# Two mixture-of-experts layers: float32 matmuls on 32-column tiles in place of split fp32r ones, with the weighted sum over experts kept in PSUM

## The chip, the cores and the metric

The kernel runs on one core of one Trainium2 chip. The time is the device time of one execution in microseconds (us); lower is better. A core has five engines with instruction streams of their own: TensorE (PE) for matmuls, with its weight loads (PEld) beside them, VectorE (DVE), ScalarE (ACT), GpSimd (POOL), and SyncE (SP), which here only issues DMAs. They meet through semaphores. TensorE writes only to PSUM, 8 banks of 128 partitions x 512 float32 values.

## What is computed

Four residual layers on x of 2 x 1024 tokens with 128 features: attention A, experts, attention B, experts. The change concerns the two expert layers, which share their weights:

```python
def _ffn(x, w1, w2, w3):
    return jax.nn.silu(x @ w1.T) * (x @ w3.T) @ w2.T
...
shared = jnp.zeros_like(xf)
for i in range(sw1.shape[0]):                  # 2 shared experts
    shared = shared + _ffn(xf, sw1[i], sw2[i], sw3[i])
logits = xf @ router_w.T + expert_bias         # 8 routed experts
rw, sel = jax.lax.top_k(logits, TOPK)          # TOPK = 2
rw = jax.nn.softmax(rw, axis=-1)
combine = jnp.einsum('tk,tke->te', rw, jax.nn.one_hot(sel, E))
...
acc = acc + cw[:, None] * _ffn(xf, e1, e2, e3) # for every expert, cw its column of combine
```

xf is the layernormed input, the hidden width is 256. Every expert is computed for every token and weighted with its column of `combine` (zero for most tokens). All of it is float32.

## The kernel before

Features lie on the partitions and the 2048 tokens on the free axis, in four slices t of C = 512. `experts` runs over NX = 10 experts (two shared, then eight routed). For each expert and slice, TensorE does `up(i, w)` twice, for the halves hh of the hidden width: banks hh and 2 + hh get x @ w1 and x @ w3. ScalarE takes silu of bank hh into `sl` (L879), VectorE multiplies by bank 2 + hh into `G` (`gate`, L903). Then `down(i, first, n)` contracts both halves with w2 into bank 4 + n % 2.

A float32 value is kept as two fp32r values, high and low, and every product as three matmuls: high x low, low x high, high x high (L831 to L833, L845 to L847). Hence `layernorm_transposed` writes xh (L125) and xl (`low`, L85); GpSimd splits each expert's weights into wh and wl (`split`, L748, L750); ScalarE rounds G to Gh (L883) and VectorE takes Gl = G - Gh (L907). The result of `down` is multiplied by the routing weights `cw` on VectorE (`weigh`, L917, into `tmp`) and added to `acc` on GpSimd (L813). At the end TensorE transposes acc (L871) and VectorE adds it to X (L991).

`cw` is one expert's routing weights, spread over all partitions: the combine matrix is transposed on TensorE at n == 6 of the first pair of experts, copied to `cT` (L980), stored to DRAM, and loaded expert by expert as a 1 MB broadcast (L794); for the shared experts it is filled with ones. The router runs on VectorE in nineteen steps `route(s)` between the gates. Weights and `cw` have two buffers each.

The order on TensorE is written by hand: `up` 0 to 2, the router's matmuls (L855, L856), then for every n `up(2n+3)`, `up(2n+4)`, `down(n)`. An `up(w)` waits for the gate of w - 2, which frees its banks. Experts go in pairs; the three middle pairs are a hardware loop. Each layer and each layernorm is a `Block`; all engines meet at its end.

The first attention layer holds float32 matmuls in the form that the change uses. In `values`, four matmuls with weights of 32 columns write the four quarters of bank 7's partitions, each with its own stream of probabilities (GR = 32; L589):

```python
for i in range(HG):
    u = G * HG + i
    ins = nc.tensor.matmul(PS[GR * i:GR * (i + 1), 7, off:C], Va[:, u, kt, :],
                           PT[(2 * n + i // 2) % NPB][:, i % 2, off:C], start=kt == 0, stop=chunk_end(n))
ins.then_inc(pv_done, 1)
```

There are 96 such steps in the kernel, half of them with all 512 columns. L1259, in the second attention layer, is a plain float32 matmul of 128x128 weights on 128 columns.

Of the kernel before, what the change touches and what calls it, by code (L numbers as in the profile page):

```python
# [4 lines left out]
P = 128  # L5
B, S, E = 2, 1024, 128
N = B * S
# [10 lines left out]
C = 512  # L18
# [47 lines left out]
def layernorm_transposed(nc, tag, X, xh, xl, ident, PS, meanwhile=None, nrm=None):  # L66
# [4 lines left out]
    with ExitStack() as c:  # L71
# [16 lines left out]
        def _(dve):  # L88
# [612 lines left out]
def experts(nc, tag, X, xh, xl, PS, d, ident, cw_dram):  # L701

    WC = 3 * HID
    with ExitStack() as c:
        sb = lambda n, s, t: c.enter_context(nc.sbuf_tensor(f"{tag}_{n}", s, t))  # L710
        sem = lambda n: c.enter_context(nc.semaphore(f"{tag}_{n}"))
        raw = [sb(f"raw{j}", [P, WC], f32) for j in range(2)]
        wh = [sb(f"wh{j}", [P, WC], f32r) for j in range(2)]
        wl = [sb(f"wl{j}", [P, WC], f32r) for j in range(2)]
        cw = [sb(f"cw{j}", [P, N], f32) for j in range(2)]
        sl = [sb(f"sl{i}", [P, C], f32) for i in range(4)]
        G = [sb(f"G{i}", [P, C], f32) for i in range(4)]
        Gh = [sb(f"Gh{i}", [P, C], f32r) for i in range(4)]
        Gl = [sb(f"Gl{i}", [P, C], f32r) for i in range(4)]
        tmp = [sb(f"tmp{i}", [P, C], f32) for i in range(2)]  # L720
        acc = sb("acc", [P, N], f32)
        h_ready, silu_ready, g_ready, gh_ready, gl_ready, y_ready, tmp_ready, acc_ready, w_hi, w_ready, tr, held = (
            sem(n) for n in ("h_ready", "silu_ready", "g_ready", "gh_ready", "gl_ready", "y_ready", "tmp_ready",
                             "acc_ready", "w_hi", "w_ready", "tr", "held"))
        w_ld = [sem(f"w_ld{j}") for j in range(2)]
        cw_ld = [sem(f"cw_ld{j}") for j in range(2)]
        NI = NX // 2

        rw = sb("rw", [P, NE], f32)
        rwp = sb("rwp", [P, 2 * NE], f32r)  # L730
        rwh, rwl = rwp[:, 0:NE], rwp[:, NE:2 * NE]
# [7 lines left out]
        r_ld, r_split, logits, low_logits, routed, exp_ready, cmb_tr, cT_ready, cw_st = (  # L739
            sem(n) for n in ("r_ld", "r_split", "logits", "low_logits", "routed", "exp_ready", "cmb_tr", "cT_ready", "cw_st"))  # L740
# [3 lines left out]

        def split(pool, e, i, j):
            pool.wait_ge(w_ld[j], 16 * (i + 1))
            hold(pool, held)
            nc.gpsimd.tensor_copy(wh[j][:, :], raw[j][:, :]).then_inc(w_hi, 1)  # L748
            pool.wait_ge(w_hi, e + 1)
            nc.gpsimd.tensor_tensor(wl[j][:, :], raw[j][:, :], wh[j][:, :], ALU.subtract).then_inc(w_ready, 1)  # L750

        def prepare(block):
            @block.sync
            def _(sp):
                for j in range(2):
                    sp.dma_start(raw[j][:, :], d["f_w"][j]).then_inc(w_ld[j], 16)
                sp.dma_start(rw[:, :], d["router"]).then_inc(r_ld, 16)
                sp.dma_start(bias[:, :], d["ebias"].broadcast_to([P, NE])).then_inc(r_ld, 16)
                sp.dma_start(rank[:, :], d["rank"].broadcast_to([P, NE])).then_inc(r_ld, 16)

            @block.gpsimd
            def _(pool):
                split(pool, 0, 0, 0)
                pool.wait_ge(r_ld, 48)
                nc.gpsimd.tensor_copy(rwh, rw[:, :]).then_inc(r_split, 1)
                pool.wait_ge(r_split, 1)
                nc.gpsimd.tensor_tensor(rwl, rw[:, :], rwh, ALU.subtract).then_inc(r_split, 1)
                split(pool, 1, 0, 1)

        layernorm_transposed(nc, f"{tag}_ln", X, xh, xl, ident, PS, prepare)  # L770
        block = c.enter_context(nc.Block())

        def each_pair(eng, body):
            body(0, True, False)
# [5 lines left out]
        def _(sp):  # L780
            def body(i, first, last):
                if last:
                    return
# [665 lines left out]
```

## Time and profile before

| | |
|---|---|
| time, median of 3 runs | 1689.46 us (1686.12 to 1691.74) |
| profiled execution | 1689.69 us, its span 1687.8 us |
| TensorE busy | 1514.8 us, 90% |
| VectorE busy | 1360.0 us, 81% |
| ScalarE busy | 982.4 us, 58% |
| GpSimd busy | 522.8 us, 31% |
| TensorE's granted clock, mean | 0.955 of full speed |
| first expert layer, first matmul to last add into X | 393.24 to 583.57 us |
| second expert layer, the same | 1487.16 to 1682.14 us |

A busy share is an average over stages with different limits. PE spans are modelled at their ends and overlap, since matmuls are pipelined, so the distance between starts tells the pace and not the length of one. Full clock is 2.4 GHz, the lower level of the granted clock 1.2 GHz.

### The profile page before, as it was taken

The numbers are of one execution on the slowest core, as the hardware profiler recorded it, in microseconds if no ns is written. First come the engines' busy times: TensorE is split into PE (matmuls) and PEld (weight loads), VectorE is DVE, ScalarE is ACT, GpSimd is POOL, SyncE is SP. The second block draws the span as 40 slices with busy tenths as digits, with TensorE's granted clock in tenths as the row PEclk, the third lists the DMA queues.
The fourth block names the chain that finished last, engine by engine and source line by source line (L and its number), as shares of the span: only waits on it lengthen the run. The fifth ranks groups of instructions, "written<-read, shape, count | busy, mean of one in ns | idle before, by whom it ended". The sixth has DMA issues, their size and how long they took to land. (4 is left out here: it accounts for less than half of the span.)

```text
span 1687.8 us, 26397 instructions
## 1 busy us (share of the span) xinstructions
PE 1514.8 (90%) x8338; PEld 1206.9 (72%) x8338; DVE 1360.0 (81%) x2220; ACT 982.4 (58%) x1690; POOL 522.8 (31%) x485
## 2 busy tenths in 40 slices
PE   4289999977799786999999999999999999787997
PEld 3145556546688554888888888888888888665886
DVE  6287777636798835999999999999999999766886
ACT  2045555554355344777777777777777777443553
POOL 4402211122354432233332233332233330013543
PEclk9599999997999987999999999999999999888999
DMA  3600100000344364343223343223343223003374
GB/s 108 183 1 22 36 20 20 1 20 11 61 88 89 79 238 106 76 88 83 54 50 86 76 87 80 56 51 79 83 87 77 56 54 75 20 10 70 78 84 60
DMA packets 81001, 113.82 MB, mean 67 GB/s; under 512 B 6834, under 2 KB 59058, under 8 KB 80819
## 3 DMA queue, kind: packets, MB, share of 16 engines
q1 hardware_dynamic: 80082, 109.98, 29.1%
q10 hardware_dynamic: 864, 3.15, 0.6%
q8 instruction: 31, 0.51, 0.1%
q14 instruction: 24, 0.19, 0.0%
HBM read 46.86 MB, written 15.86 MB: 37 GB/s over the span
## 5 line engine op out<-in xcount | busy, mean ns | idle before, releaser
L242 ACT ACTIVATE ab_PTh<-PS 128x512 fp32r<-128x512 f32 x512 | 278.7, 596 | 213.5 <-PE PS L196 213.5
L248 DVE TENSOR_TENSOR ab_PTl<-PS,ab_PTh 128x512 fp32r<-128x512 f32 x512 | 329.4, 685 | 30.1 <-ACT ab_PTh L242 19.6
L222 DVE TENSOR_REDUCE ab_nmax<-PS 128x1 f32<-128x1024 f32 x256 | 311.0, 1215 | 30.7 <-PE PS L184 30.7
L228 ACT ACTIVATE ab_probs<-PS,ab_nmax 128x1024 f32<-128x1024 f32 x256 | 286.7, 1120 | 2.6 <-DVE ab_nmax L222 2.6
L196 PE MATMUL PS<-ident,ab_probs 128*128 128x128 f32 x2048 | 266.5, 273 | 0.1
L196 PEld LDWEIGHTS PS<-ident,ab_probs 128*128 128x128 f32 x2048 | 237.6, 141 | 27.9 <-issue 1.1
L182 PE MATMUL PS<-ab_K,ab_QS 128*128 128x512 f32 x512 | 224.0, 438 | 13.3 <-PEq L1130 12.4
L659 DVE TENSOR_REDUCE pa_NMP<-PS 128x4 f32<-128x512 f32 x288 | 176.4, 683 | 64.9 <-PE PS L539 64.2
L184 PE MATMUL PS<-ab_K,ab_QS 128*128 128x512 f32 x512 | 202.3, 395 | 0.0
L213 PE MATMUL PS<-ab_PTl,ab_V 128*128 128x512 f32 x512 | 201.9, 394 | 0.0
L213 PE MATMUL PS<-ab_PTh,ab_V 128*128 128x512 f32 x512 | 200.5, 392 | 0.8 <-ACT ab_OT L258 0.8
L1097 POOL TENSOR_TENSOR ab_T<-ab_T 128x1024 f32<-128x1024 f32 x32 | 78.8, 2464 | 391.3 <-DVE ab_T L1085 391.3
L630 ACT ACTIVATE ca_PT<-PS 128x1024 f32<-128x1024 f32 (+1 forms) x192 | 149.0, 810 | 83.4 <-PE PS L570 81.7
L879 ACT ACTIVATE e_sl<-PS 128x512 f32<-128x512 f32 x160 | 95.8, 598 | 161.2 <-PE PS L833 161.2
L903 DVE TENSOR_TENSOR e_G<-e_sl,PS 128x512 f32<-128x512 f32 x160 | 109.1, 682 | 54.9 <-ACT e_sl L879 53.9
L831 PE MATMUL PS<-xl,e_wh 128*128 128x512 f32 x320 | 130.9, 409 | 24.9 <-DVE e_G L903 19.1
L907 DVE TENSOR_TENSOR e_Gl<-e_G,e_Gh 128x512 fp32r<-128x512 f32 x160 | 144.7, 904 | 0.2
L813 POOL TENSOR_TENSOR e_acc<-e_acc,e_tmp 128x512 f32<-128x512 f32 x72 | 94.4, 1312 | 138.0 <-DVE e_tmp L917 135.6
L643 POOL TENSOR_SCALAR_AFFINE_SELECT ca_PT<-ca_PT 128x256 f32<-128x256 f32 x128 | 52.0, 407 | 256.8 <-ACT ca_PT L630 254.3
L832 PE MATMUL PS<-xh,e_wl 128*128 128x512 f32 x320 | 128.2, 401 | 0.0
L833 PE MATMUL PS<-xh,e_wh 128*128 128x512 f32 x320 | 128.0, 400 | 0.0
L182 PEld LDWEIGHTS PS<-ab_K,ab_QS 128*128 128x128 f32 x512 | 97.7, 191 | 25.0 <-issue 12.8
(188 smaller groups left out, 2668.8 us busy)
## 6 DMA issues: line engine op xcount, KB each, us to landing
e_cw<-cw SPq DMA_DIRECT2D x16, 1024.0 KB, 16.2
ab_K<-ab_rh SPq DMA_DIRECT2D x64, 256.0 KB, 5.0
ab_K<-ab_T SPq DMA_DIRECT2D x64, 256.0 KB, 5.1
ab_QS<-ab_rh SPq DMA_DIRECT2D x32, 256.0 KB, 3.0
ab_QS<-ab_T SPq DMA_DIRECT2D x32, 256.0 KB, 3.7
ab_VS<-v_b SPq DMA_DIRECT2D x16, 512.0 KB, 4.2
e_raw<-in_f_w SPq DMA_DIRECT2D x20, 384.0 KB, 16.2
v_b<-ab_probs SPq DMA_DIRECT2D x8, 512.0 KB, 2.6
```

Source lines behind the costliest of these rows:

```text
L182: ins = nc.tensor.matmul(out, q, K1[j][:, h * C:h * C + n], start=True, stop=causal and not last)
L184: ins = nc.tensor.matmul(out, q, K2[j][:, h * C:h * C + n], start=False, stop=True)
L196: ins = nc.tensor.transpose(PS[:, TB[m % PL0], (kt - a) * P:(kt - a + 1) * P], prob[k % 2][:, kt * P:(kt + 1) * P], ident[:, :])
L213: ins = nc.tensor.matmul(PS[0:vm, 6, q0:C], V[j][:, kt, :], part[:, kt, q0:C], start=kt == 0 and part is PTh[g], stop=kt == nk - 1 and par ...
L222: nc.vector.tensor_reduce(nmax[:, k % 4:k % 4 + 1], src, AX.X, ALU.max, negate=True).then_inc(A.max_ready, 1)
L228: nc.scalar.activation(prob[k % 2][:, 0:w], flat(bank(k))[:, 0:w], ACT.Exp, bias=nmax[:, k % 4:k % 4 + 1], scale=1.0, **kw).then_inc(A.p_r ...
L242: nc.scalar.activation(part(k, PTh, a, b), src(m, a, b), ACT.Copy).then_inc(A.ph_ready, 1)
L248: nc.vector.tensor_tensor(part(k, PTl, a, b), src(m, a, b), part(k, PTh, a, b), ALU.subtract).then_inc(A.pl_ready, 1)
L630: nc.scalar.activation(PT[t % NPB][:, :, off:C], PS[:, bk:bk + 2, off:C], ACT.Exp).then_inc(p_ready, 1)
L659: nc.vector.tensor_reduce(NMP[G % 2][:, :, qt, kt:kt + 1], o4, AX.X, ALU.max, negate=True).then_inc(m_free, 1)
L831: nc.tensor.matmul(PS[:, bk, :], wh[j][:, cs], xl[:, x], start=True, stop=False)
L907: nc.vector.tensor_tensor(Gl[w % 4][:, :], G[w % 4][:, :], Gh[w % 4][:, :], ALU.subtract).then_inc(gl_ready, 1)
```

## The change

Both expert layers are rewritten, and the layernorm ahead of them.

- xh, xl and all high and low parts are gone; the layernorm writes one float32 `xn`. The matmuls are float32, each cut into four of 32 output columns, which write the four 32-partition quarters of a bank.
- All ten experts' weights have buffers of their own, loaded from the layernorm on; so have all eight `cw`, loaded one behind the other once `cT` is there. The shared experts have no `cw`.
- GpSimd multiplies G by `cw` into `GW` ahead of `down`. `down` of all ten experts accumulates in the four banks 4 to 7, one for each slice: start at expert 0, stop at expert 9. `tmp` and `acc` are gone.
- At the end ScalarE copies the four banks into Y, TensorE transposes, VectorE adds to X.
- `up` runs four ahead of `down` in place of three; G and GW have eight buffers. The transpose of the combine matrix stands before `up(14)`, in bank 0, and `up(14)` waits for its copy. The router's matmuls stand behind `up(1)`. The loops are unrolled.

```diff
-                if a % 4 == 3 and a > 4:
+                if xl is not None and a % 4 == 3 and a > 4:
                     low(dve, a // 4 - 1)
-            low(dve, 3)
+            if xl is not None:
+                low(dve, 3)
...
-def experts(nc, tag, X, xh, xl, PS, d, ident, cw_dram):
+def experts(nc, tag, X, PS, d, ident, cw_dram):
+    NW, NQ = 8 * NX, 4 * NX
+    SH = 2
+    AHEAD, GBUF = 4, 8
...
+        TURN = 14
...
-                for j in range(2):
-                    sp.dma_start(raw[j][:, :], d["f_w"][j]).then_inc(w_ld[j], 16)
+                sp.dma_start(W[:, 0, :], d["f_w"][0]).then_inc(w_ld[0], 16)
                 sp.dma_start(rw[:, :], d["router"]).then_inc(r_ld, 16)
                 sp.dma_start(bias[:, :], d["ebias"].broadcast_to([P, NE])).then_inc(r_ld, 16)
                 sp.dma_start(rank[:, :], d["rank"].broadcast_to([P, NE])).then_inc(r_ld, 16)
...
+                for i in range(1, NX):
+                    sp.dma_start(W[:, i, :], d["f_w"][i]).then_inc(w_ld[i], 16)
+
+        layernorm_transposed(nc, f"{tag}_ln", X, xn, None, ident, PS, prepare)
...
         @block.sync
         def _(sp):
...
+            sp.wait_ge(cT_ready, 1)
+            sp.dma_start(cw_dram.rearrange("t e p -> (t e) p"), cT[:, :]).then_inc(cw_st, 16)
+            sp.wait_ge(cw_st, 16)
+            for i in range(NE):
+                sp.dma_start(cw[:, i, :].rearrange("p (t q) -> p t q", q=P),
+                             cw_dram[:, i, :].unsqueeze(0).broadcast_to([P, NT, P])).then_inc(cw_ld[i], 16)
 
         @block.gpsimd
         def _(pool):
...
+            for w in range(8 * SH, NW):
+                x, t = w // 8, (w // 2) % 4
+                if w % 8 == 0:
+                    pool.wait_ge(cw_ld[x - SH], 16)
+                if w >= 8 * SH + GBUF:
+                    pool.wait_ge(y_done, (w - GBUF) // 2 + 1)
+                pool.wait_ge(g_ready, w + 1)
+                nc.gpsimd.tensor_tensor(GW[w % GBUF][:, :], G[w % GBUF][:, :], cw[:, x - SH, t * C:(t + 1) * C],
+                                        ALU.mult).then_inc(gw_ready, 1)
...
+            def up(w):
+
+                x, t, hh = w // 8, (w // 2) % 4, w % 2
                 if w % 8 == 0:
+                    pe.wait_ge(w_ld[x], 16)
+                if w >= 2:
+                    pe.wait_ge(g_ready, w - 1)
+                if w == TURN:
+                    pe.wait_ge(routed, CMB + 1)
+                    nc.tensor.transpose(PS[:, hh, 0:P], flat(cmb), ident[:, :]).then_inc(cmb_tr, 1)
+                    pe.wait_ge(cT_ready, 1)
                 for bk, col in ((hh, hh * P), (2 + hh, HID + hh * P)):
-                    cs = slice(col, col + P)
-                    nc.tensor.matmul(PS[:, bk, :], wh[j][:, cs], xl[:, x], start=True, stop=False)
-                    nc.tensor.matmul(PS[:, bk, :], wl[j][:, cs], xh[:, x], start=False, stop=False)
-                    ins = nc.tensor.matmul(PS[:, bk, :], wh[j][:, cs], xh[:, x], start=False, stop=True)
+                    for q in range(0, P, GR):
+                        ins = nc.tensor.matmul(PS[q:q + GR, bk, :], W[:, x, col + q:col + q + GR],
+                                               xn[:, t * C:(t + 1) * C], start=True, stop=True)
                 ins.then_inc(h_ready, 1)
...
+            def down(n):
+
+                x, t = n // 4, n % 4
+                if x < SH:
+                    pe.wait_ge(g_ready, 2 * n + 2)
+                else:
+                    pe.wait_ge(gw_ready, 2 * (n - 4 * SH) + 2)
+                if n == 0:
+                    pe.wait_ge(routed, 1)
                 for hh in range(2):
...
+                    src = (G if x < SH else GW)[(2 * n + hh) % GBUF]
+                    for q in range(0, P, GR):
+                        col = 2 * HID + hh * P + q
+                        ins = nc.tensor.matmul(PS[q:q + GR, 4 + t, :], W[:, x, col:col + GR], src[:, :],
+                                               start=x == 0 and hh == 0, stop=x == NX - 1 and hh == 1)
+                ins.then_inc(y_done, 1)
+
+            up(0)
+            up(1)
+            pe.wait_ge(r_ld, 48)
             for t in range(NT):
...
+                ins = nc.tensor.matmul(PS[:, 6, t * NE:(t + 1) * NE], xn[:, t * P:(t + 1) * P], rw[:, :],
+                                       start=True, stop=True)
             ins.then_inc(logits, 1)
...
+            for w in range(2, AHEAD):
+                up(w)
+            for n in range(NQ):
+                for w in (2 * n + AHEAD, 2 * n + AHEAD + 1):
+                    if w < NW:
+                        up(w)
+                down(n)
+            for t in range(4):
+                pe.wait_ge(y_out, t + 1)
+                for a in range(4):
+                    col = t * C + a * P
+                    ins = nc.tensor.transpose(PS[:, t, a * P:(a + 1) * P], Y[:, col:col + P], ident[:, :])
+                ins.then_inc(tr, 1)
...
+            for w in range(NW):
+                act.wait_ge(h_ready, w + 1)
+                if w >= 4:
+                    act.wait_ge(g_ready, w - 3)
                 nc.scalar.activation(sl[w % 4][:, :], PS[:, w % 2, :], ACT.Silu).then_inc(silu_ready, 1)
...
+            for t in range(4):
+                act.wait_ge(y_done, 4 * (NX - 1) + t + 1)
+                nc.scalar.activation(Y[:, t * C:(t + 1) * C], PS[:, 4 + t, :], ACT.Copy).then_inc(y_out, 1)
...
+            for w in range(NW):
+                gate(w)
+                if 1 <= w <= 5:
+                    for s in range(3 * w - 3, min(3 * w, DIF + 1)):
+                        route(s)
+                if w in (7, 8):
+                    for s in range(13 + 3 * (w - 7), 16 + 3 * (w - 7)):
+                        route(s)
+                if w == TURN - 2:
+                    dve.wait_ge(cmb_tr, 1)
+                    nc.vector.tensor_copy(cT[:, :], PS[:, TURN % 2, 0:P]).then_inc(cT_ready, 1)
+            for t in range(4):
+                dve.wait_ge(tr, t + 1)
+                x = flat(X[:, 4 * t:4 * t + 4, :])
+                nc.vector.tensor_tensor(x, x, PS[:, t, :], ALU.add)
```

## Rows read from the trace of the kernel before

**Rows 1.** The page: busy us, share of the span, instructions.
```profile
PE 1514.8 (90%) x8338; PEld 1206.9 (72%) x8338; DVE 1360.0 (81%) x2220; ACT 982.4 (58%) x1690; POOL 522.8 (31%) x485
```

**Rows 2.** Windows, the expert layers: us, busy (x) by engine, clock, DMA share, GB/s.
```profile
393.24:583.57 190.33, 175.54 (x769) 142.32 (x769) 151.51 (x225) 93.87 (x164) 78.78 (x58) 0.97 0.31 61
1487.16:1682.14 194.98, 179.16 (x769) 145.36 (x769) 148.18 (x225) 93.71 (x164) 78.43 (x58) 0.94 0.40 60
```

**Rows 3.** Windows, stretches of the first expert layer and its layernorm.
```profile
376.00:380.00 4.00, 0.00 (x0) 0.00 (x0) 3.93 (x20) 1.23 (x1) 1.03 (x2) 0.66 0.59 199
...
393.00:398.00 5.00, 4.76 (x12) 3.77 (x13) 0.69 (x1) 1.88 (x2) 3.55 (x2) 0.52 0.28 82
...
454.00:461.00 7.00, 5.30 (x15) 3.92 (x16) 6.33 (x8) 2.24 (x4) 5.62 (x4) 0.63 0.71 125
461.00:576.00 115.00, 114.18 (x502) 93.67 (x500) 101.91 (x141) 62.95 (x113) 56.27 (x41) 1.00 0.38 78
```

**Rows 4.** Timeline (start, length in us), first matmuls of two `down`, one period apart.
```profile
566.86 0.39 PE L845 MATMUL PS<-e_Gl,e_wh 128*128 128x512 f32 x1
...
570.93 0.39 PE L845 MATMUL PS<-e_Gl,e_wh 128*128 128x512 f32 x1
```

**Rows 5.** Waits of TensorE, first expert layer: us in total, times, longest us.
```profile
PE PS L831 <- DVE e_G L903: 10.0, 3, 8.4
...
PE PS L845 <- DVE e_Gl L907: 1.4, 1, 1.4
```

**Rows 6.** Timeline, TensorE and its weight loads, a burst of narrow float32 matmuls.
```profile
264.66 3.64 PE L589 MATMUL PS<-ca_PT,pa_Va 128*32 128x512 f32 x32
268.23 0.62 PE L570 MATMUL PS<-ca_QX,pa_KZ 128*128 128x384 f32 x2
...
265.11 0.13 PEld L589 LDWEIGHTS PS<-ca_PT,pa_Va 128*32 128x32 f32 x4 [0.30 <-ACT ca_PT L630]
...
267.26 0.13 PEld L589 LDWEIGHTS PS<-ca_PT,pa_Va 128*32 128x32 f32 x4 [0.30 <-issue]
```

**Rows 7.** Group of L589 by form (busy us, mean ns); timeline, plain float32 matmuls.
```profile
L589 PE MATMUL PS<-ca_PT,pa_Va 128*32 128x512 f32 x384 | 46.2, 598 | 0.0
...
728.27 1.05 PE L1259 MATMUL PS<-ab_Wo,ab_OT 128*128 x8
```

**Rows 8.** Groups by line, first expert layer: busy us, mean ns | idle before, releaser.
```profile
L903 DVE TENSOR_TENSOR e_G<-e_sl,PS 128x512 f32<-128x512 f32 x80 | 54.5, 681 | 23.4 <-ACT e_sl L879 23.0
...
L879 ACT ACTIVATE e_sl<-PS 128x512 f32<-128x512 f32 x80 | 47.9, 598 | 78.3 <-PE PS L833 78.3
L813 POOL TENSOR_TENSOR e_acc<-e_acc,e_tmp 128x512 f32<-128x512 f32 x36 | 47.5, 1320 | 69.2 <-DVE e_tmp L917 66.8 <-DMA e_raw<-in_f_w 2.4
```

**Rows 9.** Timeline, from the copy of cT to the landed `cw` and weights.
```profile
436.19 0.28 DVE L980 COPY e_cT<-PS 128x128 f32<-128x128 f32 x1
...
438.05 0.38 SPq L794 DMA_DIRECT2D e_cw<-cw  x1
...
438.49 5.37 SPq L787 DMA_DIRECT2D e_raw<-in_f_w  x1
...
454.36 0.69 DVE L917 TENSOR_TENSOR e_tmp<-PS,e_cw 128x512 f32<-128x512 f32 x1 [10.45 <-DMA e_cw<-cw]
...
455.30 0.82 POOL L748 CAST e_wh<-e_raw 128x768 fp32r<-128x768 f32 x1 [13.13 <-DMA e_raw<-in_f_w]
```

**Rows 10.** Groups by line: the low parts of the layernorm's output.
```profile
L85 DVE TENSOR_TENSOR xl<-PS,xh 128x512 fp32r<-128x512 f32 x5 | 3.4, 688 | 0.9 <-ACT xh L125 0.9
```

**Rows 11.** Timeline, the first of the router's matmuls and the matmul behind them.
```profile
399.58 0.17 PE L855 MATMUL PS<-e_rwp,xl 128*128 128x16 f32 x1
...
403.07 0.48 PE L831 MATMUL PS<-xl,e_wh 128*128 128x512 f32 x1
```

**Rows 12.** Timeline, the last matmul of the layer and the adds into X.
```profile
577.88 0.39 PE L847 MATMUL PS<-e_Gh,e_wh 128*128 128x512 f32 x1
...
581.09 2.48 DVE L991 TENSOR_TENSOR X<-X,PS 128x512 f32<-128x512 f32 x4 [2.09 <-PE PS L871]
```

More of the change, by code:

```diff
@@ L780, in _ @@
         def _(sp):
-            def body(i, first, last):
-                if last:
-                    return
-                for j in range(2):
-                    e = i * 2 + j
-                    sp.wait_ge(w_ready, e + 1)
-                    sp.dma_start(raw[j][:, :], d["f_w"][e + 2]).then_inc(w_ld[j], 16)
-                    if first and j == 0:
-                        sp.wait_ge(cT_ready, 1)
-                        sp.dma_start(cw_dram.rearrange("t e p -> (t e) p"), cT[:, :]).then_inc(cw_st, 16)
-                        sp.wait_ge(cw_st, 16)
-                    sp.wait_ge(tmp_ready, e * 4 + 4)
-                    sp.dma_start(cw[j][:, :].rearrange("p (t q) -> p t q", q=P),
-                                 cw_dram[:, e, :].unsqueeze(0).broadcast_to([P, NT, P])).then_inc(cw_ld[j], 16)
@@ L803, in body @@
-            def body(i, first, last):
-                for j in range(2):
-                    for t in range(4):
-                        n = i * 8 + j * 4 + t
-                        a = acc[:, t * C:(t + 1) * C]
-                        pool.wait_ge(tmp_ready, n + 1)
-                        if first and j == 0:
-                            nc.gpsimd.tensor_copy(a, tmp[t % 2][:, :]).then_inc(acc_ready, 1)
-                        else:
-                            pool.wait_ge(acc_ready, n - 3)
-                            nc.gpsimd.tensor_tensor(a, a, tmp[t % 2][:, :], ALU.add).then_inc(acc_ready, 1)
-                    if not last:
-                        split(pool, i * 2 + j + 2, i + 1, j)
@@ L857, in _ @@
             ins.then_inc(logits, 1)
-            def body(i, first, last):
-                for n in range(8):
-                    if first and n == 6:
-                        pe.wait_ge(routed, CMB + 1)
-                        nc.tensor.transpose(PS[:, 7, 0:P], flat(cmb), ident[:, :]).then_inc(cmb_tr, 1)
-                    for w in (2 * n + 3, 2 * n + 4):
-                        if not last or w < 16:
-                            up(i, w)
-                    down(i, first, n)
-            each_pair(pe, body)
@@ L869, in _ @@
-            pe.wait_ge(acc_ready, 4 * NX)
-            for t in range(NT):
-                ins = nc.tensor.transpose(PS[:, t // 4, (t % 4) * P:(t % 4 + 1) * P], acc[:, t * P:(t + 1) * P], ident[:, :])
-                if t % 4 == 3:
-                    ins.then_inc(tr, 1)
+            for w in range(2, AHEAD):
[5 more added lines that the diff above has]
+                down(n)
@@ L879, in silu @@
                 nc.scalar.activation(sl[w % 4][:, :], PS[:, w % 2, :], ACT.Silu).then_inc(silu_ready, 1)
-            def high(i, w):
-                act.wait_ge(g_ready, i * 16 + w + 1)
-                nc.scalar.activation(Gh[w % 4][:, :], G[w % 4][:, :], ACT.Copy).then_inc(gh_ready, 1)
-            silu(0, 0)
-            def body(i, first, last):
-                for w in range(16):
-                    if not last or w < 15:
-                        silu(i, w + 1)
-                    high(i, w)
-                    if first and w == 8:
-                        act.wait_ge(routed, DIF + 1)
-                        nc.scalar.activation(e, dif, ACT.Exp).then_inc(exp_ready, 1)
@@ L935, in route @@
                     dve.wait_ge(logits, 1)
[L936 to L939 removed]
+                    ins = tt(lg, PS[:, 6, 0:NT * NE].rearrange("p (t e) -> p t e", e=NE), rows(bias[:, :]), ALU.add)
                 else:
```

142 lines of the change are left out of this document (26 added, 116 removed).

## The prediction

> **What bounds the kernel now.** I read the page first: TensorE has work for 90% of the span [rows 1]. That is a mean over stages, so the windows come next. The change touches only the two expert layers, from their first matmul to their last add into X: 190.3 and 195.0 us of the span of 1687.8 us [rows 2]. In the settled part of the first layer, 461 to 576 us, TensorE is busy for 114.18 of 115 us at full granted clock [rows 3]. The first matmuls of two successive `down` start 4.07 us apart [rows 4]. Such a period holds two `up` (6 matmuls each) and one `down` (6): 18 matmuls, 4.07 / 18 = 0.226 us each. So TensorE sets the pace; VectorE, ScalarE and GpSimd (101.91, 62.95 and 56.27 us in the same window) follow it. Outside this the waits show what it loses: 10.0 us behind VectorE's gate (8.4 of them in one piece) and 1.4 us in the last `down` [rows 5]. The long piece is really a DMA: VectorE stands until `cw` has landed at 454.36 us [rows 9], and afterwards the clock is 0.63 for 7 us [rows 3], 7 x 0.37 = 2.6 us more.
>
> I rebuild the first layer from these: 40 periods x 4.07 = 162.8, router matmuls 3.5 [rows 11], half clock at the start, 5 us at 0.52 [rows 3], about 2.3 of lost work, waits 11.4, clock after the wait 2.6, end 5.7 (577.88 to 581.09 + 2.48 = 583.57 us) [rows 12]. Sum 188.3 against 190.3: 2.0 us are in small waits.
>
> **The matmuls.** Three fp32r matmuls of 512 columns over the whole array (3 x 0.226 = 0.68 us) become one set of four float32 matmuls of 32 output columns each. The kernel has this form already, in the first attention layer: L589, float32, 128x32 weights, 512 moving columns, four of them to the four quarters of one bank. Its records come two per instruction: 96 `values` steps x 4 = 384 instructions, 768 records. In the burst at 264.66 us there are 32 records, that is 16 instructions or four sets, and the next matmul of another form starts 3.57 us later [rows 6]. Inside the burst weights load four at a time, from 265.11 to 267.26 us in five steps: 0.43 us per four records, 0.86 us per set; 3.57 is 8 x 0.43 and 0.13 for getting in and out. Against the hope that a pass is cheaper for another reason: a plain float32 matmul of 128 columns also leaves two records, 8 of them in 1.05 us [rows 7]. A record is drawn about 0.16 longer than its pace (0.39 against 0.226 in [rows 4]), so (1.05 - 0.16) / 8 = 0.11 each, which for 512 columns is 0.44 a pass. Four narrow tiles together cost the same as one wide pass, not less.
>
> A layer has 80 `up` of two sets and 40 `down` of two: 240 sets. 240 x 0.86 = 206.4 us in place of 162.8. The bounds of a set: 0.853 if the 0.43 is really two clock periods per column at 2.4 GHz (204.8 us), and 0.96 if each set pays what the group's mean pays (46.2 us / 48 sets, edges of bursts included) [rows 7], 231 us. I take 0.86, since here the sets follow each other as inside a burst.
>
> **Who else could set the pace.** One period is now 6 x 0.86 = 5.16 us. VectorE does two gates, 2 x 0.68; ScalarE two silus, 2 x 0.60; GpSimd two multiplies of 128x512 by `cw`, priced as the add of the same shape in L813, 2 x 1.32 = 2.64 us [rows 8]. All fit. The loop from an `up` back to the second next one runs over silu and gate, about 0.60 + 0.68 + 0.1; between them TensorE has at least one other `up` (1.72), and a `down` as well in the settled part. With AHEAD 4 a `down` comes 10 us after its gate. The split of activations and weights, the weighing on VectorE and the sum on GpSimd go away, all from engines that were not last, so by themselves they bring nothing. The accumulation over experts in PSUM adds no matmul.
>
> **Start of a layer.** Two of the four `low` steps of the layernorm stand between the norms, one behind the last copy: about 0.69 each [rows 10], and with them goes 2.0 us of the way to the first matmul. The ten weight loads stand in SP's queue behind W of expert 0 and the router's three. While loads of this size have the queue to themselves (376 to 380 us) the engines move 199 GB/s [rows 3]: 10 x 384 KB in some 20 us from the start of the layernorm. Expert 1 is wanted 35 us after that and each further one 20.6 us later; what stands behind the loads on SP is only the cT store, wanted 55 us in. Half clock costs about what it did, 2.2 us. Router matmuls: 16 float32 ones for 32 fp32r ones, two records each, again 3.5 us [rows 11]; bounds 1.8 (if the count decides) and 4.5.
>
> **The turn of the routing weights.** Before `up(14)` TensorE transposes cmb and waits until VectorE has copied it: 0.3 + 0.3 (L980 took 0.28) [rows 9] and two hand-overs, 0.9 us, where nothing else runs on TensorE. VectorE waits for that transpose behind gate 12, and gate 13 with it; `up(15)` needs gate 13 and comes 1.7 us later, which covers it. From the end of the copy (436.47) to the landed `cw` (454.36) it was 17.9 us [rows 9]. Then GpSimd multiplies twice, 2.6: `down(8)` can start 20.6 us after the copy. TensorE has 8 `up` and 3 `down` to do before it, 11 x 1.72 = 18.9. A wait of 1.7 us is left; bounds 0 and 5 (the landing may be 3 us later with seven more loads queued behind it). The queue serves in order: the 384 KB raw load issued at 438.49, right behind `cw`, landed at 455.30, just after it [rows 9]. So the 10 us wait and its clock loss shrink to 1.7, and later `cw` loads, one per 20.6 us, keep ahead at 16.3 us each.
>
> **End of a layer.** Behind the last `down` came weigh, add, sixteen transposes and the adds into X, 5.7 us, after a 1.4 us wait. Now a ScalarE copy of the last quarter, its transposes and the last adds: the four adds of 2.48 [rows 12] start once a transpose of the first quarter is there, 0.8 us: 3.3 us.
>
> **Sum.** 206.4 + 3.5 + 2.2 + 0.9 + 1.7 + 3.3 = 218.0, and 1.0 for small waits (half of what the rebuilt layer left open): 219.0 us from first matmul to last add. First layer 219.0 - 190.3 - 2.0 = +26.7, second 219.0 - 195.0 - 2.0 = +22.0: +48.7 us. The profiled execution took 1689.7 us (1.9 outside its span), the median of the runs is 1689.5. Predicted 1738 us.
>
> **Rivals.** (A) Forecast, own range 1728 to 1752 (a set of 0.853 to 0.88, the turn's wait 0 to 5). (B) The sets don't chain: each `up` changes bank twice, which L589's bursts don't show, and each set pays the edge: 0.96, +24 us a layer, 1787. For: the mean of the group; against: inside a burst sets chain although every one has its own wait ahead of it.
> (C) The other side. The place is the set: in L589 the four tiles stream four different tiles of probabilities, here all four stream the same xn. If it were the four streams that make a pass 0.43 and not 0.23 (the pace of an fp32r matmul [rows 4]), a set would be 2 x 0.226 = 0.45. TensorE 240 x 0.41 = 98 us less a layer, but `down(8)` would then wait 20.6 - 11 x 0.90 = 10.7 us in place of 1.7 and lose 2.6 in clock as before: 87 us less, twice: 1738 - 173 = 1565. It decides from 0.76 us a set (48.7 / 480 = 0.10 below 0.86): under that the change is not slower. Against it stands the plain float32 row, one stream and still 0.44 for 512 columns. The Trainium skill (TensorE: Matmul & The Clock Gate, Part 3, Measured speedup vs the span model) says that tiles packed in this way take about one matmul's time plus some 4 ns for each tile. By that rule with one fp32r matmul as the unit this rival would come true; with a float32 pass of 0.43 as the unit it gives 2 x 0.44, A; the trace agrees with the second.
> (D) The eight `cw` loads share the DMA engines instead of going one by one: the first lands with the rest, up to 8 x 16.3 = 130 us after issue, a stall of some 110 us a layer, up to 1955. It decides once the first lands over 15 us after issue. The order seen behind `cw` speaks against it.
> (E) A stage of narrow float32 tiles alone lets the granted clock fall: at half clock +206 us a layer, 2150. In 2.4 to 3.6 us bursts beside other matmuls it doesn't fall [rows 6], and no longer stretch is in the trace.
>
> **How the numbers follow.** A 0.70, B 0.13, C 0.08, D 0.04, E 0.03, and 0.02 for a set near 0.76 that ends within 0.3%. The range from 1724 to 1788 takes in A with its unknown costs and B, and leaves out C, D, E. No change of under 0.3% (5 us) can be told in a measurement of this kernel. Faster 0.08, same 0.02, slower 0.90.
>
> **What would show it.** Right: starts of first matmuls of a `down` 5.2 us apart, TensorE at 99% of 460 to 590 us, VectorE under 40% busy there, first matmul of the layer 2 us earlier behind the layernorm, a wait of 0 to 5 us ahead of the ninth `down`, 3.3 us behind the last. Wrong: a period of 2.7 us (C) or of 5.8 (B), one long wait of tens of us for GW (D), a clock of 0.5 over the layer (E), or waits for the gate in every period, which would mean that I misjudged the loop over silu and gate.

## The result and the profile after

The changed kernel takes 1723.62 us, median of 4 runs (1720.4 to 1727.39); the kernel before, run beside it, 1688.15 us (1686.12 to 1691.74, 4 runs). The ratio is 1.0209, interval 1.0179 to 1.0238: slower, as forecast, by 35 us and not by 49. The profiled execution took 1720.4 us, its span is 1718.7 us, 30.9 us longer than the span of before. It is the fastest of the four, and the parts below are read from it: they add up to these 31 us and not to the 35 of the medians.

The page answers [rows 1]:

```profile
PE 1583.7 (92%) x10738; PEld 1053.7 (61%) x10738; DVE 1172.3 (68%) x1970; ACT 903.0 (53%) x1538; POOL 518.0 (30%) x485
```

TensorE has 68.9 us more to do, VectorE 187.7 us and ScalarE 79.4 us less. The kernel is slower although two engines were relieved so much, so the sum of their work is not what sets the end.

The windows of the two expert layers, of the first 5 us of the first and of 100 us out of its middle answer [rows 2, 3] (columns: us, busy (x) of PE, PEld, DVE, ACT, POOL, then clock, DMA share, GB/s):

```profile
386.41:601.13 214.72, 212.58 (x1969) 67.56 (x1969) 62.26 (x104) 54.08 (x88) 81.68 (x64) 1.00 0.21 44
1498.91:1712.98 214.07, 212.48 (x1969) 67.56 (x1969) 62.19 (x104) 54.07 (x88) 81.68 (x64) 1.00 0.27 46
...
386.41:391.41 5.00, 5.00 (x45) 2.52 (x45) 1.36 (x2) 2.44 (x3) 0.00 (x0) 1.00 0.34 132
460.00:560.00 100.00, 100.00 (x936) 30.29 (x932) 26.49 (x39) 22.69 (x38) 49.98 (x40) 1.00 0.24 50
```

The layers are 24.4 and 19.1 us longer than in [rows 2]. TensorE is busy for 212.6 of 214.7 us, all of it at full granted clock, the first 5 us too, where [rows 3] have 0.52. VectorE needs 62 us in place of 152, and TensorE gains nothing by it.

The timeline has the layernorm, the start, the turn of the routing weights, the first multiply by `cw` and the end (start, length in us, idle before and its releaser):

```profile
375.10 3.19 DVE L93 BATCH_NORM_STATS2 e_ln_bn<-X 128x6 f32<-128x128 f32 x16 [0.33 <-PEq L495]
...
378.73 0.17 DVE L100 TENSOR_TENSOR e_ln_st<-e_ln_st 128x16 f32<-128x16 f32 x1
...
380.89 4.20 DVE L113 TENSOR_SCALAR e_ln_nrm<-X,e_ln_st 128x128 f32<-128x128 f32 x16
...
386.41 3.64 PE L787 MATMUL PS<-e_xn,e_W 128*32 128x512 f32 x32 [0.94 <-PEq L71]
389.98 3.74 PE L812 MATMUL PS<-e_rw,e_xn 128*128 128x8 f32 x32
393.65 2.78 PE L787 MATMUL PS<-e_xn,e_W 128*32 128x512 f32 x24
...
423.34 0.29 DVE L909 COPY e_cT<-PS 128x128 f32<-128x128 f32 x1 [2.35 <-PE PS L783]
423.68 3.64 PE L787 MATMUL PS<-e_xn,e_W 128*32 128x512 f32 x32 [0.38 <-DVE e_cT L909]
...
440.76 7.47 POOL L769 TENSOR_TENSOR e_GW<-e_G,e_cw 128x512 f32<-128x512 f32 x6 [72.94 <-DMA e_cw<-cw]
443.32 1.92 PE L804 MATMUL PS<-e_GW,e_W 128*32 128x512 f32 x16 [0.55 <-POOL e_GW L769]
...
500.00 1.90 PE L804 MATMUL PS<-e_GW,e_W 128*32 128x512 f32 x16
...
505.15 1.90 PE L804 MATMUL PS<-e_GW,e_W 128*32 128x512 f32 x16
...
597.96 1.97 PE L826 MATMUL PS<-ident,e_Y 128*128 128x128 f32 x16
...
598.65 2.48 DVE L913 TENSOR_TENSOR X<-X,PS 128x512 f32<-128x512 f32 x4 [4.39 <-PE PS L826]
```

The reader sees five things.

- Two successive `down` start 5.15 us apart (500.00 and 505.15; [rows 4] had 4.07): six sets of 0.858 us.
- From the first BN_STATS to the first expert matmul it is 386.41 - 375.10 = 11.3 us. Before it was 17.3 in the first layer and 17.4 in the second.
- The first `cw` has landed at 440.76, 17.1 us behind the end of the copy (423.63), and the ninth `down` came only 0.55 us late.
- The turn costs 0.7 us between two `up` (422.97 to 423.68).
- From the last `down` to the last add it is 601.13 - 597.96 = 3.2 us.

The waits of TensorE over the first layer answer [rows 5]. Where 11.4 us stood, 1.0 is left. The first line is the wait ahead of the layer's first matmul (1.7 us before) and not in the 11.4:

```profile
PE PS L787 <- PEq L71: 0.9, 1, 0.9
PE PS L804 <- POOL e_GW L769: 0.6, 1, 0.6
PE PS L787 <- DVE e_cT L909: 0.4, 1, 0.4
```

The forecast beside this, by its own terms (us, first layer; "rest" is what the others leave of 214.72):

| term | forecast | measured |
|---|---|---|
| 240 sets | 206.4 | 206.0 |
| router matmuls | 3.5 | 3.7 |
| half clock at the start | 2.2 | 0 |
| turn | 0.9 | 0.7 |
| wait for `cw` | 1.7 | 0.6 |
| end | 3.3 | 3.2 |
| small waits, rest | 1.0 | 0.5 |
| **layer** | **219.0** | **214.7** |
| start of the layer, against before | -2.0 | -6.0 |

With the second layer (214.1; start -6.1) the parts are 24.39 + 19.09 - 5.95 - 6.08 = +31.5 against a forecast of +48.7. Of the 17.2 us between them the two starts carry 8.0, the clock 4.4, and small waits, `cw` and the turn the other 4.8.

### The profile page after: what moved, and what is told of

Same layout as the page of the kernel before. It is cut to its first block and busy times, and to the rows that moved or that the text cites. A ratio compares the mean times of both kernels' runs of the same rounds, so it can differ in the third digit from the quotient of the medians.

```text
span 1718.7 us, 30405 instructions
## 1 busy us (share of the span) xinstructions
PE 1583.7 (92%) x10738; PEld 1053.7 (61%) x10738; DVE 1172.3 (68%) x1970; ACT 903.0 (53%) x1538; POOL 518.0 (30%) x485
## 5 line engine op out<-in xcount | busy, mean ns | idle before, releaser
L787 PE MATMUL PS<-e_xn,e_W 128*32 128x512 f32 x2560 | 289.1, 592 | 2.6 <-PEq L71 1.9
L769 POOL TENSOR_TENSOR e_GW<-e_G,e_cw 128x512 f32<-128x512 f32 x128 | 163.4, 1280 | 327.5 <-DMA e_cw<-cw 181.0
L787 PEld LDWEIGHTS PS<-e_xn,e_W 128*32 128x32 f32 x2560 | 82.8, 110 | 191.1 <-issue 186.2
L804 PE MATMUL PS<-e_GW,e_W 128*32 128x512 f32 x1024 | 120.9, 592 | 0.6 <-POOL e_GW L769 0.6
L540 PE MATMUL PS<-pa_KZ,pa_QB 128*128 128x512 f32 x288 | 113.5, 433 | 2.1
```

Of the source, the lines that this page charges most:

```text
L769: nc.gpsimd.tensor_tensor(GW[w % GBUF][:, :], G[w % GBUF][:, :], cw[:, x - SH, t * C:(t + 1) * C], ALU.mult).then_inc(gw_ready, 1)
L787: ins = nc.tensor.matmul(PS[q:q + GR, bk, :], W[:, x, col + q:col + q + GR], xn[:, t * C:(t + 1) * C], start=True, stop=True)
L804: ins = nc.tensor.matmul(PS[q:q + GR, 4 + t, :], W[:, x, col:col + GR], src[:, :], start=x == 0 and hh == 0, stop=x == NX - 1 and hh == 1)
```

## The experiments

Two questions were open: what had made the layer start 4 us earlier than I counted, and what the float32 form costs apart from the rest of the change. Each run was timed against the kernel before. Beside each I give the way from the first BN_STATS to the first expert matmul ("start") and from there to the last add ("layer"), for both layers; the median of the kernel before beside a run was 1686.6 to 1688.2 us.

### 1. GpSimd's work put back into the layernorm

Nothing uses what these four instructions write. They are the split that the change took out, of the weights of two experts:

```diff
+            @block.gpsimd
+            def _(pool):
+                for j in range(2):
+                    pool.wait_ge(w_ld[j], 16)
+                    nc.gpsimd.tensor_copy(Y[:, 0:WC], W[:, j, :]).then_inc(extra, 1)
+                    pool.wait_ge(extra, 2 * j + 1)
+                    nc.gpsimd.tensor_tensor(Y[:, WC:2 * WC], W[:, j, :], Y[:, 0:WC], ALU.subtract).then_inc(extra, 1)
+                    pool.wait_ge(extra, 2 * j + 2)
```

> The changed kernel with GpSimd's work of the kernel before put back into the layernorm alone: two times a copy and a subtraction of 128x768, results unused. Theory P (GpSimd's work holds up VectorE's small instructions there): from the layernorm's first statistics to the first expert matmul 11.3 us become 14.5 to 15.5 a layer, the first matmuls run at half clock again (about 2 us a layer), in all +10 to +12 us on the changed kernel. Rival (GpSimd runs beside and the 17.3 us of before came from the low parts alone): 11.3 stays, total within 2 us of the changed kernel.

Measured: 1735.44 us (ratio 1.0297, 1.0271 to 1.0324), start 15.7 and 15.6 us in place of 11.3, layers 214.3 and 215.8. The timeline of this run:

```profile
377.72 1.82 POOL L755 TENSOR_TENSOR e_Y<-e_W,e_Y 128x768 f32<-128x768 f32 x1
377.90 1.66 DVE L100 TENSOR_TENSOR e_ln_st<-e_ln_st 128x16 f32<-128x16 f32 x1
...
382.06 5.56 DVE L113 TENSOR_SCALAR e_ln_nrm<-X,e_ln_st 128x128 f32<-128x128 f32 x16
...
389.39 3.64 PE L797 MATMUL PS<-e_xn,e_W 128*32 128x512 f32 x32 [1.24 <-PEq L71]
```

A VectorE instruction on 16 numbers per partition takes 1.66 us and ends with GpSimd's subtraction (379.54 and 379.56); in the changed kernel it takes 0.17. The sixteen norms take 5.56 us in place of 4.20. That is the mechanism: a GpSimd instruction holds up many of VectorE's until it ends, and the layernorm is a chain of short ones.

The same stretch of the kernel before, which the rows ahead of the prediction don't show:

```profile
378.88 0.82 POOL L748 CAST e_wh<-e_raw 128x768 fp32r<-128x768 f32 x1 [10.19 <-DMA e_raw<-in_f_w]
379.20 0.54 DVE L96 TENSOR_TENSOR e_ln_st<-e_ln_bn 128x16 f32<-128x16 f32 x1
...
379.79 1.81 POOL L750 TENSOR_TENSOR e_wl<-e_raw,e_wh 128x768 fp32r<-128x768 f32 x1
379.97 1.67 DVE L100 TENSOR_TENSOR e_ln_st<-e_ln_st 128x16 f32<-128x16 f32 x1
...
382.03 0.82 DVE L104 TENSOR_TENSOR e_ln_st<-e_ln_st 128x16 f32<-128x16 f32 x1
...
382.91 1.80 POOL L750 TENSOR_TENSOR e_wl<-e_raw,e_wh 128x768 fp32r<-128x768 f32 x1
383.14 0.25 DVE L107 RECIPROCAL e_ln_st<-e_ln_st 128x16 f32<-128x16 f32 x1 [0.28 <-ACT e_ln_st L122]
383.43 1.31 DVE L108 TENSOR_TENSOR e_ln_st<-e_ln_st 128x16 f32<-128x16 f32 x1
```

These rows were there to be read before the forecast. Against the changed kernel, where L96 takes 0.19 us and the other three 0.17, they are 0.35 + 1.50 + 0.65 + 1.14 = 3.6 us longer. In the second layer other instructions of the same chain are hit (L103, L108, L111 and the first norms), again 3.7 us in all. Not every instruction is held: L107 has one input, runs beside the second subtraction and takes 0.25 us as in the changed kernel. The Trainium skill (SBUF — State Buffer, SBUF: two separate sides) says that VectorE and GpSimd share one pair of ports, that whichever starts first has it for its whole instruction, and that a VectorE instruction with two SBUF inputs is among those that take it, against a GpSimd instruction that reads SBUF. By that rule L100 and L108 must stand until L750 ends, and the trace agrees: 379.97 + 1.67 = 381.64 and 379.79 + 1.81 = 381.60.

The clock was the part of the expectation that failed in the profiled execution:

```profile
389.39:394.39 5.00, 5.00 (x45) 2.53 (x45) 1.36 (x2) 2.44 (x3) 0.00 (x0) 1.00 0.02 5
```

I had taken the longer idle time of TensorE for what halves the clock at the start of a layer. Ahead of the layernorm's transposes TensorE idles 11.2 us here, 10.9 in the kernel before and 7.2 in the changed one, and the clock is full all the same. But this execution is the fastest of the four (1728.75 us): the others took 1733.3 to 1738.1 us, with a mean granted clock of 0.962 to 0.965 over the kernel where this one has 0.970. No trace of them is kept, so where their clock fell is not known.

### 2. The same delay without GpSimd

Six VectorE instructions without a use, 4.3 us, in the layernorms of the expert layers:

```diff
             ch.then(tt(t, dif, dif, ALU.mult))
+            if xl is None:
+                for _ in range(6):
+                    ch.then(tt(flat(nrm[:, 0:4, :]), flat(X[:, 0:4, :]), flat(X[:, 4:8, :]), ALU.add))
```

> The changed kernel with six VectorE additions of 128x512, about 4.2 us, in the chain of the experts' layernorm, results unused, GpSimd idle. If the length of TensorE's idle time decides on the clock at the start: layernorm to first matmul 15.5 us, half clock in the first matmuls as in the kernel before, about +6 us a layer, +12 in all. If the clock had another cause in the kernel before: full clock from the start, +4.2 a layer, +8.5 in all.

Measured: 1731.44 us (1.0268, 1.0244 to 1.0293), start 15.8 and 15.7, layers 217.3 and 214.2. The first 5 us again ran at full clock, but in the first layer the clock fell right behind them:

```profile
390.21:395.21 5.00, 5.00 (x45) 2.52 (x45) 1.35 (x2) 2.44 (x3) 0.00 (x0) 1.00 0.01 3
395.21:403.21 8.00, 8.00 (x45) 4.59 (x48) 1.05 (x5) 0.60 (x1) 0.00 (x0) 0.57 0.00 0
```

These 8 us at 0.57, with TensorE busy throughout, account for a first layer 3.1 us longer than the second, and neither expectation had them. So 4.4 us more of start, made in two ways, cost 8 us of the median here and 12 in run 1, against 8.8 for two layers. It is on the path about one for one, whoever makes it; the 3 us over it in run 1 go with the lower clock of its slower executions.

### 3. The kernel before with no split inside the layernorm

The counterpart on the old structure: GpSimd's three splits move from the layernorm to the start of the experts' block.

```diff
-            @block.gpsimd
-            def _(pool):
-                split(pool, 0, 0, 0)
...
         def _(pool):
+            split(pool, 0, 0, 0)
...
+            split(pool, 1, 0, 1)
...
+            pe.wait_ge(r_split, 2)
```

> The kernel before with the first two weight splits and the router's moved from the layernorm to the start of the experts' block. Theory P: layernorm to the end of its low parts 3 to 4 us shorter (17.3 to about 13.5 us up to the block), then TensorE waits 2.7 us for the first split, net -1 us a layer. Rival: layernorm unchanged, 2.7 us more a layer, +5 us in all.

Measured: 1685.84 us (0.9989, 0.9974 to 1.0004): no change that can be told. Inside it, though, the parts move as run 1 says:

```profile
378.31 3.19 DVE L93 BATCH_NORM_STATS2 e_ln_bn<-X 128x6 f32<-128x128 f32 x16 [0.33 <-PEq L494]
...
381.94 0.17 DVE L100 TENSOR_TENSOR e_ln_st<-e_ln_st 128x16 f32<-128x16 f32 x1
...
391.90 1.28 ACT L877 ACT_TABLE_LOAD   x1 [0.99 <-PEq L71]
392.01 0.82 POOL L748 CAST e_wh<-e_raw 128x768 fp32r<-128x768 f32 x1 [22.48 <-POOLq L71]
```

L100 takes 0.17 us again, and the layernorm, up to where the experts' block begins at 391.90, takes 13.6 us instead of about 17.2: 3.6 less. But now the matmuls wait for the split of expert 0, which begins there (start 16.5 us). The changed kernel needs no split, so it keeps the 3.6 us, and with the low parts that are gone as well (2.3) this makes its 5.9.

### 4. The kernel before with its turn earlier

The routing weights' transpose, copy and `cw` loads come two `down` sooner, and the router's steps stand closer together for it; the arithmetic is the same.

```diff
-                    if first and n == 6:
+                    if first and n == 4:
...
-                    if first and w == 8:
+                    if first and w == 6:
...
-                    if first and w == 15:
+                    if first and w == 9:
```

> The kernel before with the router's steps closer together and the transpose of the combine matrix two periods earlier (n == 4 in place of 6). If the long wait of 8.4 (second layer 7.4) us is the load of cw alone: it goes, and with it 2.6 to 5 us of lowered clock behind it: -11 us a layer, about 1666 us. Rival: the wait only moves (the weight loads behind cw in the queue come last): at most -3 a layer.

Measured: 1666.12 us (0.9886, 0.9863 to 0.9909). The windows and the waits of its first layer:

```profile
395.00:575.57 180.57, 173.66 (x769) 142.05 (x769) 151.56 (x225) 93.84 (x164) 77.98 (x58) 0.98 0.33 65
```

```profile
PE PS L831 <- DVE e_G L903: 1.3, 1, 1.3
```

Of the wait for the gate 1.3 us stay where [rows 5] have 10.0, and the layers are 9.8 and 14.9 us shorter. In the second layer more than the load of `cw` goes: the kernel before also waits 2.5 us there for a weight split, and its clock is 0.58 from 1542 to 1558 us. The change under study contains this gain (its wait fell to 0.6 us) and is slower all the same.

### 5. The changed kernel with 128-column float32 matmuls

```diff
-                    for q in range(0, P, GR):
-                        ins = nc.tensor.matmul(PS[q:q + GR, bk, :], W[:, x, col + q:col + q + GR],
-                                               xn[:, t * C:(t + 1) * C], start=True, stop=True)
+                    ins = nc.tensor.matmul(PS[:, bk, :], W[:, x, col:col + P],
+                                           xn[:, t * C:(t + 1) * C], start=True, stop=True)
```

and the same in `down`.

> The changed kernel with plain float32 matmuls of 128 output columns in place of four of 32. By the plain row of the kernel before (0.11 us per 128 columns and pass) a set costs 0.86 to 0.89: period 5.15 to 5.35 us, total 1722 to 1737. If the narrow tiles are what makes float32 bearable: a set of over 1.0 us, period over 6 us, total over 1790.

Measured: 1724.53 us (1.0231, 1.0209 to 1.0254). The timeline of two successive `down`:

```profile
500.12 1.88 PE L802 MATMUL PS<-e_GW,e_W 128*128 128x512 f32 x4
...
505.27 1.88 PE L802 MATMUL PS<-e_GW,e_W 128*128 128x512 f32 x4
```

The period is 5.15 us with a quarter of the instructions. Four tiles of 32 columns cost what one of 128 costs, so cutting into tiles neither helps nor hurts here. The expectation of 5.15 to 5.35 held.

### 6. The kernel before with the new matmul form alone

The splits and low parts are still made, but the products with the low parts are left out: the four narrow matmuls read the rounded words only.

```diff
-                    nc.tensor.matmul(PS[:, bk, :], wh[j][:, cs], xl[:, x], start=True, stop=False)
-                    nc.tensor.matmul(PS[:, bk, :], wl[j][:, cs], xh[:, x], start=False, stop=False)
-                    ins = nc.tensor.matmul(PS[:, bk, :], wh[j][:, cs], xh[:, x], start=False, stop=True)
+                    for q in range(0, P, GR):
+                        ins = nc.tensor.matmul(PS[q:q + GR, bk, :], words(wh[j][:, col + q:col + q + GR]), words(xh[:, x]),
+                                               start=True, stop=True)
```

> The kernel before with only the matmul form changed: sets of four narrow float32 matmuls on the high parts, all other work (splits, low parts, weighing, sum) left in; the products with the low parts are left out. Theory (the form costs 0.86 against 0.68 a set, and the rest of the change gives back the difference): period 5.15 us, +43 us a layer, less the wait for cw and its clock (8 to 11), total about 1755. Rival (the form costs less than that and something of the new structure, GpSimd ahead of down say, takes the time): total under 1725.

Measured: 1759.41 us (1.043, 1.0409 to 1.045), layers 227.1 and 229.5:

```profile
393.22:620.33 227.11, 218.57 (x1969) 69.32 (x1969) 140.29 (x225) 93.71 (x164) 77.09 (x58) 0.98 0.25 52
```

```profile
PE PS L832 <- DVE e_G L904: 4.1, 2, 3.8
```

The form alone costs 72.8 us, 36.8 and 34.5 of them in the layers; about 1755 us was expected. It is less than 40 x (5.15 - 4.07) = 43.2 a layer because a slower TensorE comes later to the wait for `cw`: that wait goes from 10.0 to 4.1 us.

### 7. The changed kernel with the matmuls of before

The new structure (weights by expert in one buffer, weighing ahead of `down`, sum over experts in four banks, an early turn), but with splits and three fp32r matmuls:

```diff
-        xn = sb("xn", [P, N], f32)
+        wh = [sb(f"wh{j}", [P, WC], f32r) for j in range(3)]
+        wl = [sb(f"wl{j}", [P, WC], f32r) for j in range(3)]
...
-        TURN = 14
+        TURN, LAGW = 10, 2
...
+                    nc.tensor.matmul(PS[:, bk, :], wh[x % 3][:, cs], xl[:, xs], start=True, stop=False)
+                    nc.tensor.matmul(PS[:, bk, :], wl[x % 3][:, cs], xh[:, xs], start=False, stop=False)
+                    ins = nc.tensor.matmul(PS[:, bk, :], wh[x % 3][:, cs], xh[:, xs], start=False, stop=True)
...
+                if w % 8 == 4 and x + 2 < NX:
+                    split(pool, x + 2)
```

> The new structure (weights on the activations, sum of all experts in four banks, copies by ScalarE at the end) with the split fp32r matmuls of before, the router's turn four up earlier so that cw is in time; the product is split behind the weighting. Theory: period 4.07 us, layer 173 to 177 us, total 1645 to 1660. Rival: GpSimd's multiply holds up VectorE's low parts (both read two tiles of SBUF), period 4.6 to 5.3 us, total 1675 to 1725.

Measured: 1673.58 us (0.9922, 0.9906 to 0.9939), layers 181.6 and 184.6, starts 17.6 and 17.4. It lies between what my theory and its rival had said. A window from the middle, GpSimd's multiplies as a group (busy us, mean ns | idle before, releaser) and TensorE's waits:

```profile
460.00:560.00 100.00, 98.41 (x429) 79.79 (x428) 76.29 (x96) 53.75 (x96) 92.74 (x59) 1.00 0.24 47
```

```profile
L796 POOL TENSOR_TENSOR e_GW<-e_G,e_cw 128x512 f32<-128x512 f32 x64 | 104.5, 1655 | 18.1 <-DMA e_cw<-cw 9.1 <-DVE e_G L895 8.7
```

```profile
PE PS L831 <- DVE e_Gl L900: 3.8, 8, 1.0
```

Two `down` are 4.08 us apart, as the theory had it; the layers are longer by waits. GpSimd is busy for 92.7 of 100 us, each multiply takes 1.66 us where the changed kernel has 1.28, and TensorE waits 3.8 us for the low parts. The changed kernel takes 1723.6 - 1673.6 = 50 us more than this one: its layers are 33.2 and 29.5 us longer, its starts 6.3 and 6.1 shorter.

### 8. The kernel before, turn earlier and first split late

Run 4, and the split of expert 0 waits until the sixteen norms are done:

```diff
             def _(pool):
+                pool.wait_ge(norm_ready, NT)
                 split(pool, 0, 0, 0)
```

> The kernel before with two things: the early turn (as in the run that has it alone, 1666 us) and the first weight split held back until VectorE has done the last norm, the other splits at the start of the experts' block. Theory P: layernorm to first matmul 14 to 15 us in place of 17.4, 2.5 to 3.4 us less a layer, total 1659 to 1661. Rival (the late split only moves the hold-up to VectorE's last low parts or to TensorE's start): 1664 to 1667.

Measured: 1660.43 us (0.9833, 0.9818 to 0.9848), starts 14.7 and 14.8 where run 4 had 17.4 and 17.5. The timeline shows GpSimd behind the norms, under the transposes and copies:

```profile
387.95 0.82 POOL L748 CAST e_wh<-e_raw 128x768 fp32r<-128x768 f32 x1 [18.92 <-DVE e_ln_nrm L113]
388.86 1.81 POOL L750 TENSOR_TENSOR e_wl<-e_raw,e_wh 128x768 fp32r<-128x768 f32 x1
```

It is the second half of what run 3 could not keep: 2.7 us a layer, and 5.7 in the median.

### 9. Run 7 with GpSimd relieved

ScalarE makes the high weights of every expert but the first, GpSimd only subtracts, and the first split is late as in run 8:

```diff
+                if w == 1 or (w % 8 == 4 and w // 8 + 2 < NX):
...
+                    nc.scalar.activation(wh[x % 3][:, :], W[:, x, :], ACT.Copy).then_inc(w_hi, 1)
```

> The new structure with split fp32r matmuls, and the high part of each expert's weights made by ScalarE in place of GpSimd, the first split held back as in the other. If GpSimd (93% busy, its multiplies 1.66 us each) is what kept this structure from the 4.07 us period: the waits for low parts (3.8 and 1.9 us a layer) go, with the shorter start 5 to 8 us less a layer, total 1658 to 1664. If what it loses is VectorE and GpSimd holding each other up whatever the load: start alone, 1667 to 1670.

Measured: 1659.39 us (1657.26 to 1660.87; 0.9826, 0.9811 to 0.9841), layers 180.3 and 180.7:

```profile
460.00:560.00 100.00, 100.00 (x443) 82.72 (x442) 78.93 (x100) 58.63 (x104) 90.84 (x56) 1.00 0.26 46
```

TensorE is busy for 100 of 100 us. This beats the kernel before by 1.7% and the changed one by 3.7%, and its median can't be told from that of run 8, which keeps the old structure: no gain from moving the sum over the experts into the banks shows beside an early turn and a late split. In the profiled executions its layers are 1.8 and 3.8 us shorter than those of run 8 (182.1 and 184.5), but that execution of run 8 was its slowest, 1666.32 us.

### 10. The changed kernel again

> The changed kernel unaltered, for comparison in the same runs as the others and for the clock at the start of its expert layers: a period of 5.15 us, 11.3 us from the layernorm to the first matmul; the total 30 to 38 us over the kernel before, depending on whether the first 5 us of a layer run at full or half clock (up to 2.3 us a layer).

Measured: 1722.73 us (1.0201, 1.0185 to 1.0217). The first 5 us and the first layer:

```profile
386.52:391.52 5.00, 5.00 (x32) 1.28 (x32) 0.69 (x1) 1.84 (x2) 0.00 (x0) 0.66 0.47 181
...
386.52:602.15 215.63, 214.04 (x1969) 67.78 (x1969) 62.20 (x104) 54.07 (x88) 81.65 (x64) 0.99 0.22 45
```

The same kernel with nearly the same start (11.5 us, 11.3 above) runs its first 5 us at 0.66 here and at 1.00 in the profile above: in this kernel the clock differs from one execution to the next. Five us at 0.66 lose 1.7 us of work, and the first layer is only 0.9 us longer: TensorE, being later, no longer waits 0.6 us for `cw`. The second layer is 3.9 us longer, 1.1 of it in one wait that has no releaser in the profile. Over all profiled executions, the first 2 us of a layer ran at 1.00 in six of ten starts of the changed form (the result, runs 1, 2, 5 and 10) and at 0.50 in all fourteen starts of the kernels that split their weights, run 6 with its float32 matmuls among them. So the change may well make a full start likelier; what in it would do so no run isolates.

## Why the prediction was right or wrong

The direction and the main term were right. The change is slower because four narrow float32 matmuls (0.858 us, forecast 0.86) replace three fp32r ones (0.68), and run 6 shows this with the form alone. The size was not: the time fell 0.4 us under the range, 14 us below the forecast.

- **Reading what bounds it.** Right: TensorE sets the pace in the settled part, and relieving the other engines there brought nothing.
- **The matmuls.** Right, from the burst and not from the group's mean: period 5.15 us, forecast 5.16. That one wide pass costs the same was taken from a plain float32 row ([rows 7]) and is shown by run 5.
- **Who else could set the pace.** Right: TensorE never waits in the settled part; GpSimd is busy half of it. That the split's removal by itself brings nothing was the part of this step that failed, and it is the main miss.
- **Start of a layer.** The step that failed: I counted 2.0 us for three low parts and measured 5.95 and 6.08. The low parts account for 2.3 (13.6 in run 3 to 11.3). The other 3.6 and 3.7, together 7.3 of the 17.2 us, are GpSimd's splits, which I had put off the path because GpSimd itself was not late. They were on it through VectorE, whose instructions they held: L100 takes 1.67 us in the kernel before and 0.17 in the changed one. Run 1 puts the work back and lengthens the start by 4.4 and 4.3 us, run 3 takes it out of the old layernorm and shortens that by 3.6.
- **Half clock at the start.** Counted at 2.2 us a layer, 0 in the profiled execution. The runs show that the length of the start alone doesn't decide it (11.3 and 15.7 us at full clock, 11.5 at 0.66), nor the kernel alone (the result against run 10). Where it came, in run 10, the first layer lost 0.9 us. It should have been a bound from 0 to 2.2 and was a fixed term. What does decide is open.
- **The turn and the first `cw`.** The order of events was right, the sizes a little high: 17.1 us from copy to landing (17.9 in [rows 9]), wait 0.6 (1.7), turn 0.7 (0.9). Run 4 gives what an early turn is worth on its own in the old kernel: 9.8 and 14.9 us a layer, the regained clock included.
- **End of a layer.** Right: 3.2 us, forecast 3.3.
- **Range.** Its low end let the start of a layer and the clock give nothing. With 0 to 2.2 for the clock, and the held instructions in the layernorm read from their rows, it would have reached to 1724 - 2 x 3.6 - 2 x 2.2 = 1712 and held the time.

The rivals: B (sets don't chain) and C (a shared stream makes a set 0.45 us) are refuted by the period of 5.15 us. For C the main term of what the Trainium skill (TensorE: Matmul & The Clock Gate, Part 3, Measured speedup vs the span model) says of packed tiles holds with a float32 matmul as its unit: four narrow ones take the time of one wide (run 5). The 4 ns for each further tile don't show: for six sets of four they would make 0.07 us by that figure (an estimate), and the period is 5.15 us both ways. D (the eight loads share the engines) is refuted: the first was issued at 425.20 us and had landed at 440.76, and GpSimd waited for `cw` only once in this layer:

```profile
425.20 62.06 SPq L757 DMA_DIRECT2D e_cw<-cw  x8
...
POOL e_GW L769 <- DMA e_cw<-cw: 72.9, 1, 72.9
```

The sign that the prediction gave for D, a landing later than 15 us after issue, was badly set. It came (15.6 us), as it does in the kernel before (16.3 by [rows 9]), and no stall followed. E (the clock falls in a stage of narrow float32 tiles) is refuted by 1.00 over both layers. Full clock in every execution is more than the runs show: in run 2 its mean was 0.57 over 8 us of such a stage.

## What to carry to other kernels

Price a new form of matmul inside a burst of the same form and multiply it by its count; that carried this forecast. Before calling an engine's work free since it waits for nobody, look at the rows of its neighbour in the same microseconds: a short VectorE instruction that takes ten times its usual length beside a GpSimd one may stand in a chain that the next stage waits for, as here, and moving the GpSimd one (run 8) may be worth more than the change at hand. When a change bundles a gain with a loss, take the gain alone: the earlier turn and a late split in the old kernel gave -1.7%, the whole change +2.1%.

## What the runs showed that I had not expected

- A GpSimd subtraction of 128x768 holds VectorE instructions of 128x16 until it ends: 1.67, 1.66 and 1.31 us in place of 0.17. A GpSimd copy of that size does so too (L96 0.54 us in place of 0.19), and norms that read one tensor are held (5.56 us for sixteen against 4.20), while a reciprocal beside the subtraction is not (0.25 us both times).
- It may work the other way as well: GpSimd's multiply of 128x512 takes 1.28 us when VectorE makes gates only, and 1.65 when VectorE also subtracts from SBUF (runs 7 and 9). That the subtractions are the cause was not isolated, and the kernel before speaks against a simple rule: beside such subtractions its GpSimd add of this shape takes 1.32 us [rows 8].
- The granted clock in the first 5 us of an expert layer was 1.00 or 0.66 in two executions of the same kernel with starts of 11.3 and 11.5 us, and in run 2 it fell 5 us into a layer while TensorE was busy without a break.
